# Causal diagonal in five full half steps, shift rows copied by GpSimd, fewer early maxima in the full attention

**Profile.** One profiled execution on the slowest core, in us unless ns is written; L12 is line 12 of the kernel. 1 busy time (PEld: TensorE's weight loads), 2 busy tenths in 40 slices (PEclk: granted clock), 3 DMA queues, 4 the chain that ended last, 5 costly groups with the idle time before them and its releaser, 6 DMA issues. The chain is left out here.

```text
span 1860.1 us, 32237 instructions
## 1 busy us (share of the span) xinstructions
PE 1721.7 (93%) x13312; PEld 812.7 (44%) x13312; DVE 1159.5 (62%) x1566; ACT 1155.4 (62%) x2092; POOL 82.4 (4%) x158
## 2 busy tenths in 40 slices
PE   6899999999998999678999999999999999599999
PEld 3555444333335444334333333333333334467777
DVE  6576787888505111469899999999999852411111
ACT  3447678678883222231888888888888886143443
POOL 3011101000010000110000000000000000000000
PEclk9799999899998999779999999999999999699999
DMA  3100000000000000100000000000000000000000
GB/s 101 64 1 2 1 2 1 1 1 2 1 1 1 0 0 0 53 1 1 1 1 1 2 1 1 2 1 1 1 2 1 1 1 1 10 26 23 11 23 23
DMA packets 16769, 17.15 MB, mean 9 GB/s; under 512 B 2995, under 2 KB 13696, under 8 KB 16128
## 3 DMA queue, kind: packets, MB, share of 16 engines
q1 hardware_dynamic: 16639, 15.32, 2.6%
HBM read 14.26 MB, written 1.05 MB: 8 GB/s over the span
## 5 line engine op out<-in xcount | busy, mean ns | idle before, releaser
L560 DVE TENSOR_REDUCE maxp<-banks 128x2 f32<-128x1024 f32 (+3 forms) x800 | 945.0, 1201 | 194.1 <-PE banks L424 99.3
L540 ACT ACTIVATE probs<-banks 128x512 f32<-128x512 f32 (+3 forms) x1664 | 854.6, 571 | 222.8 <-PE banks L443 202.9
L456 PE MATMUL banks<-probs,V 128*9 128x256 f32 (+3 forms) x6272 | 491.3, 385 | 6.2 <-POOL probs L509 5.7
L443 PE MATMUL banks<-Q,K 64*128 64x512 f32 (+3 forms) x1664 | 449.8, 487 | 28.0 <-ACT Q L525 20.2
L424 PE MATMUL banks<-K,Q 64*128 64x512 f32 (+3 forms) x2232 | 421.7, 406 | 19.1 <-DVE maxp L560 17.5
L443 PEld LDWEIGHTS banks<-Q,K 64*128 64x128 f32 x1664 | 183.7, 186 | 394.6 <-ACT probs L540 306.8
L424 PEld LDWEIGHTS banks<-K,Q 64*128 64x128 f32 x2232 | 218.7, 194 | 71.9 <-DVE maxp L560 52.9
L456 PEld LDWEIGHTS banks<-probs,V 128*9 128x9 f32 x6272 | 93.2, 88 | 253.3 <-ACT probs L540 187.7
L952 DVE SCALAR_TENSOR_TENSOR x<-banks,wts,x 128x128 f32<-128x128 f32 x128 | 36.0, 345 | 196.6 <-PE banks L915 196.6
L940 ACT ACTIVATE work<-banks,eb 128x512 f32<-128x512 f32 x128 | 86.4, 688 | 104.1 <-PE banks L906 101.7
L915 PEld LDWEIGHTS banks<-work 128*128 128x128 f32 x1024 | 118.1, 192 | 11.5 <-issue 11.5
(11 more groups left out here) (126 smaller groups left out, 836.3 us busy)
## 6 DMA issues: line engine op xcount, KB each, us to landing
tables<-in_tables SPq DMA_DIRECT2D x2, 2048.0 KB, 10.2
work<-in_ew SPq DMA_DIRECT2D x16, 256.0 KB, 2.9
flex<-in_h SPq DMA_DIRECT2D x2, 1024.0 KB, 8.4
x<-in_x SPq DMA_DIRECT2D x4, 256.0 KB, 3.8
out<-x SPq DMA_DIRECT2D x4, 256.0 KB, 2.3
cst<-in_consts SPq DMA_DIRECT2D x1, 865.0 KB, 6.1
flex<-in_w SPq DMA_DIRECT2D x3, 256.0 KB, 2.9
flex<-in_w_qk SPq DMA_DIRECT2D x1, 256.0 KB, 6.1
```

Source lines behind the costliest of these rows:

```text
L443: mm = pe.matmul(ebank(e)[:, first:CW], k.K[rows, 2 * g + b, kt * P:(kt + 1) * P], k.Q[rows, n % 3, b, first:CW], start=True, stop=True)
L456: mm = pe.matmul(acc[32 * j:32 * j + HD + 1, low:high], k.V9[:, kt, g * HG + j, :], k.probs[:, slot + j, low:high], start=(kt == 0), stop= ...
L540: act.activation(k.probs[:, HG * (s % 2) + j, first:CW], ebank(e)[:, first:CW], ACT.Exp, scale=scale).then_inc(e_done, 1)
L560: dve.tensor_reduce(dst, src, AX.X, ALU.max).then_inc(m_done, 1)
```

**Starting point.**

| | us |
|---|---|
| time, median of 3 (lowest to highest) | 1871.16 (1868.39 to 1871.88) |
| the profiled execution, its own time | 1862.05 |
| span of its trace | 1860.1 |
| TensorE matmul busy, of the span | 1721.7 (93%) |
| VectorE busy | 1159.5 (62%) |
| ScalarE busy | 1155.4 (62%) |
| GpSimd busy | 82.4 (4%) |

**Computes.**

```python
x = x + _L0_attn_ref(_layernorm(x, axis=-1), ...)   # causal
x = x + _L0_ffn_ref(_layernorm(x, axis=-1), ...)
x = x + _L1_attn_ref(_layernorm(x, axis=-1), ...)   # full
x = x + _L1_ffn_ref(_layernorm(x, axis=-1), ...)

scores = jnp.einsum('bhsd,bhtd->bhst', q, k) / scale
...
attn = jax.nn.softmax(scores.astype(jnp.float32), axis=-1).astype(x.dtype)
out = jnp.einsum('bhst,bhtd->bhsd', attn, v)
```

**Change tried.** The four diagonal steps of a causal unit become three steps of five half steps in all, in which every score bank and every exponential has 512 columns: the first diagonal key block as before; a mixed step with the second (384 columns) and the fourth (128 columns) side by side; and a half step with the third block (256 columns) of two heads side by side in each bank. The ring of `probs` is counted by tile, the maxima are spread evenly over the half steps, and GpSimd masks two column ranges in a mixed half step. ScalarE copies the shift rows from PSUM once, for the first block of heads; GpSimd copies them on within Q for the second block, and the second half step of a unit waits for that. In the full attention 6 of a unit's 32 maxima pairs are formed two units ahead, in place of 12. The repeated passes in the causal layer go from 3, 2, 1, 1 (by chunk of the running unit) to 2, 1, 1, 1, and stay 3 ahead of the first unit of either layer.

```diff
-EXTRA_PASSES = (2, 1, 0, 0)
+EXTRA_PASSES, FIRST_PASSES = (1, 0, 0, 0), 3
...
+    def score_steps(n):
+        c = units[n][0]
+        whole = lambda kt: [[[(j, kt, 0, 0)] for j in (2 * b, 2 * b + 1)] for b in (0, 1)]
+        if not causal:
+            return [whole(kt) for kt in range(T)]
+        first, second, third, fourth = range(TC * c, TC * c + TC)
+        mixed = [[[(j, second, P, 0), (j, fourth, 3 * P, 3 * P)] for j in (2 * b, 2 * b + 1)] for b in (0, 1)]
+        narrow = [[[(half, third, 2 * P, 0), (2 + half, third, 2 * P, 2 * P)] for half in (0, 1)]]
+        return [whole(kt) for kt in range(first + 1)] + [mixed, narrow]
+
+    def diagonal_steps(n):
+        return range(len(score_steps(n)) - 3, len(score_steps(n))) if causal else range(0)
+
+    step_list = [score_steps(n) for n in range(NU)]
+    halves = [[(s, b) for s, step in enumerate(step_list[n]) for b in range(len(step))] for n in range(NU)]
+    exp_list = [(n, s, b, x) for n in range(NU) for s, b in halves[n] for x in (0, 1)]
+    exp_index = {job: number for number, job in enumerate(exp_list)}
+    group_base = [sum(len(step_list[m]) for m in range(n)) for n in range(NU + 1)]
+    prob_tile = lambda n, s, b, x: exp_index[n, s, b, x] % 8
+
...
-    ahead = [len(reductions(n)) * (6 if causal else 3) // 8 for n in range(NU)]
+    def pieces(n, s):
+        for b, half in enumerate(step_list[n][s]):
+            for x, job in enumerate(half):
+                for j, kt, low, at in job:
+                    yield j, kt, low, at, prob_tile(n, s, b, x)
+
+    ahead = [len(reductions(n)) * 3 // (4 if causal else 16) for n in range(NU)]
...
+    shift_at = [len(halves[n]) - (2 if causal else 3) for n in range(NU)]
+    urgent_by = [shift_at[n] - (2 if causal else 1) for n in range(NU)]
...
-        widths = [CW - first_col(n, kt) for kt in range(steps[n]) for _ in (0, 1)]
         costs = [len(reductions(m)[i][1]) * (reductions(m)[i][3] + P) for m, i in todo]
+        number = len(halves[n])
         slots, done = [], 0
-        for slot in range(len(widths)):
+        for slot in range(number):
             enough = 0
-            while enough < len(todo) and sum(costs[:enough]) * sum(widths) < sum(widths[:slot + 1]) * sum(costs):
+            while enough < len(todo) and sum(costs[:enough]) * number < (slot + 1) * sum(costs):
                 enough += 1
             if slot < 2:
                 enough = min(enough, urgent)
-            if slot >= 2 * shift_after[n]:
+            if slot >= urgent_by[n]:
                 enough = max(enough, urgent)
-            if slot == len(widths) - 1:
+            if slot == number - 1:
                 enough = len(todo)
             enough = max(enough, done)
...
+            def scores(n, s, b):
+                g = units[n][1]
+                jobs = step_list[n][s][b]
+                if s == 0 and b == 0:
                     pe.wait_ge(e_done, e_number["shift", n] + 1)
-                mm = pe.matmul(ebank(e)[:, first:CW], k.K[rows, 2 * g + b, kt * P:(kt + 1) * P],
-                               k.Q[rows, n % 3, b, first:CW], start=True, stop=True)
-                mm.then_inc(e_ready, 1)
-
-            def values(n, kt, low, high):
-                g, slot = units[n][1], HG * ((s_base[n] + kt) % 2)
-                if n in masks and kt >= masks[n]:
-                    pe.wait_ge(masked, mask_base(n, kt) + 2)
+                if s == 0 and b == 1:
+                    pe.wait_ge(spread_done, 2 * n + 2)
+                for piece in range(len(jobs[0])):
+                    for x in (0, 1):
+                        e = e_number["scores", n, s, b, x]
+                        j, kt, low, at = jobs[x][piece]
+                        if piece == 0:
+                            wait_bank(e)
+                        block, half = divmod(j, 2)
+                        rows = slice(HALF * half, HALF * half + HALF)
+                        mm = pe.matmul(ebank(e)[:, at:at + CW - low], k.K[rows, 2 * g + block, kt * P:(kt + 1) * P],
+                                       k.Q[rows, n % 3, block, low:CW], start=True, stop=True)
+                        if piece == len(jobs[x]) - 1:
+                            mm.then_inc(e_ready, 1)
+
...
+            def values(n, s, part):
+                g = units[n][1]
+                last = part == "second" or part == "whole"
+                if s in diagonal_steps(n):
+                    pe.wait_ge(masked, masks_done(n, s))
                 else:
+                    pe.wait_ge(e_done, e_number["scores", n, s, 1, 1] + 1)
+                if s == 0:
                     pe.wait_ge(acc_free, n + 1)
+                todo = sorted(pieces(n, s), key=lambda item: (item[1], item[0]))
+                for j, kt, low, at, tile in todo:
+                    middle = (CW - low) // 2
+                    a, z = {"whole": (0, 2 * middle), "first": (0, middle), "second": (middle, 2 * middle)}[part]
+                    end = s == len(step_list[n]) - 1 and last and kt == todo[-1][1]
+                    mm = pe.matmul(acc[32 * j:32 * j + HD + 1, low + a:low + z], k.V9[:, kt, g * HG + j, :],
+                                   k.probs[:, tile, at + a:at + z], start=(s == 0), stop=end)
+                if last:
                     mm.then_inc(pv_done, 1)
 
+            def values_part(n, s, b, of):
+                if s == 0 or s == len(step_list[n]) - 1 and causal or of == 1:
+                    if b == of - 1:
+                        values(n, s, "whole")
                 else:
+                    values(n, s, ("first", "second")[b])
 
...
             build_queries(1)
             for item in first_reductions(0) + last_reductions(0) + first_reductions(1):
-                score_maxima(*item, 1 + EXTRA_PASSES[0])
+                score_maxima(*item, FIRST_PASSES)
             turn_shift(0)
             for n in range(NU):
                 unit(n)
             for b in (0, 1):
-                values_part(NU - 1, steps[NU - 1] - 1, b)
-
-        if causal:
-            @block.gpsimd
-            def _(pool):
-                for n in range(NU):
-                    for kt in range(masks[n], steps[n]):
-                        first = first_col(n, kt)
-                        for b in (0, 1):
-                            slot = HG * ((s_base[n] + kt) % 2) + 2 * b
-                            tile = k.probs[:, slot:slot + 2, first:first + P]
-                            pool.wait_ge(e_done, exp_job(n, kt, 2 * b + 1) + 1)
-                            pool.affine_select(out=tile, in_=tile, compare_op=ALU.is_ge, fill=0.0, base=0,
-                                               pattern=[[0, 2], [1, P]], channel_multiplier=-1).then_inc(masked, 1)
+                values_part(NU - 1, len(step_list[NU - 1]) - 1, b, 2)
+
+        @block.gpsimd
+        def _(pool):
+            def spread_shift(n):
+                pool.wait_ge(e_done, e_number["shift", n] + 1)
+                if n and causal:
+                    pool.wait_ge(masked, masks_done(n - 1, halves[n - 1][shift_at[n - 1]][0]))
+                for half in (0, 1):
+                    pool.tensor_copy(k.Q[shift_rows(half), n % 3, 1, :], k.Q[shift_rows(half), n % 3, 0, :]
+                                     ).then_inc(spread_done, 1)
+                    pool.wait_ge(spread_done, 2 * n + half + 1)
+
+            def mask_probs(n, s, b):
+                jobs = step_list[n][s][b]
+                tile = prob_tile(n, s, b, 0)
+                tiles = k.probs[:, tile:tile + 2, :]
+                pool.wait_ge(e_done, e_number["scores", n, s, b, 1] + 1)
+                if [at for _, _, _, at in jobs[0]] == [0, 2 * P]:
+                    parts = [tiles.rearrange("p x (i w) -> p (x i) w", i=2)[:, :, 0:P]]
+                else:
+                    parts = [tiles[:, :, at:at + P] for _, _, _, at in jobs[0]]
+                for part in parts:
+                    pool.affine_select(out=part, in_=part, compare_op=ALU.is_ge, fill=0.0, base=0,
+                                       pattern=[[0, part.shape[1]], [1, P]], channel_multiplier=-1).then_inc(masked, 1)
+
+            spread_shift(0)
+            for n in range(NU):
+                for h, (s, b) in enumerate(halves[n]):
+                    if s in diagonal_steps(n):
+                        mask_probs(n, s, b)
+                    if h == shift_at[n] and n + 1 < NU:
+                        spread_shift(n + 1)
 
...
-                    rows = slice(HALF * half + SHIFT_ROW, HALF * half + HALF)
-                    copy = act.activation(k.Q[rows, n % 3, :, :],
-                                          ebank(e)[rows, :].unsqueeze(1).to_broadcast([HALF - SHIFT_ROW, 2, CW]), ACT.Copy)
+                    copy = act.activation(k.Q[shift_rows(half), n % 3, 0, :], ebank(e)[shift_rows(half), :], ACT.Copy)
                 copy.then_inc(e_done, 1)
 
             take_queries(0)
             take_queries(1)
             take_shift(0)
             for n in range(NU):
```

(110 more changed lines are left out.)

**Estimate beforehand.** TensorE was taken to set the pace inside both attentions, and VectorE alone at the full attention's start; 16 (shift) + 15 (passes) + 5 (maxima pairs, net) + 2 (exponentials) - 5 (masks) = 33 us, so 1838 us, range 1810 to 1866.

**Effect.** Faster: a run takes 3.9% less time than it did.

The changed kernel took 1796.70 us (median of 4, 1793.48 to 1800.41), the kernel before 1869.78 us in the same comparison: a ratio of 0.9613, 95% interval 0.9586 to 0.9640, or 73.1 us.

A forecast was written before the change was run, and what follows sets the result against it.

The forecast's parts named there:

- The failed step: Causal diagonal: six exponentials fewer per unit free ScalarE, mostly not the limit, for 2 us; mask waits take back 5 us.
- The masks: Mixed diagonal step: values wait for two selects of 0.41 us a half step, only one half step between; 5 us lost.
- The shift: Shift copies between exponentials: two cost 1.2 in place of 2.0 us, removing most of TensorE's 0.67 us a unit; 16 us.
- The repeated passes: Chunks 0 and 1: each pair loses a pass, 32 us of TensorE, but VectorE takes over as limit; 15 us.
- the adverse case that was forecast: Early causal units: TensorE pauses, its clock falls over some 100 us; with mask waits, near 1890 us; slower had chance 0.11.
- The six maxima pairs: Full attention's start, VectorE alone busy: six pairs fewer give 7 us; they return in the second last unit for 2 us.

**Why the prediction was right in direction and wrong in size.**

The largest single part of the measured gain, and the main cause of the miss, is the layout of the causal diagonal, which the prediction had counted as a loss. With the old layout alone put back (four steps in eight half steps, with 512, 384, 256 and 128 columns, and the maxima spread by those widths) the kernel took 1823.9 us in place of 1796.7: of the 73 us the layout is worth 27 by these times and 31 to 34 by ratio to the kernel before.

- **The failed step: the diagonal as +2 us for six exponentials fewer, and -5 us for longer waits on masks.** It priced the half steps by ScalarE's instructions and by the masks, and gave TensorE's own work there no term, without a reason. ScalarE was rightly not the limit: with the new layout and 16 exponentials a unit's diagonal the kernel took 1799.5 us, and a unit of chunk 2 29.66 us against 29.62. But a half step costs TensorE time whatever its width. A pair of score matmuls of 128 columns takes 0.33 us and one of 384 columns 0.46, while both side by side in one half step take 0.50; counted to the start of what follows, they take 0.26 and 0.28 us apart and 0.35 together. The Trainium skill's page "TensorEngine Tiling (Array Packing)", under Key Properties, says that changing the tiling mode drains TensorE; scores and values here use different tilings (64 rows by 128 columns and 128 by 9), which fits, but no run here measured the drain by itself.
- **The masks went the other way.** The prediction took back 5 us because the mixed step needs two selects with one half step between. In the old layout the values wait as well, in four steps a unit instead of three: with the shift already on GpSimd, TensorE is idle 0.69 us of a 9.68 us diagonal stretch with the old layout, all of it behind masks, and 0.18 of 7.63 with the new one. With the old layout and the masks left out, a unit of chunk 2 fell from 31.27 to 30.43 us, and the new layout takes it to 29.62. So about half of the gain on the diagonal is the wait over exponential, mask and value product. The other half is TensorE's own work, in three half steps and 16 value matmul instructions fewer a unit, and no run tells these two apart.
- **The shift: forecast 16 us, measured 23 to 26.** With both copies on ScalarE again the kernel took 1819.4 us. The mechanism was right and the size was off: the term was taken from TensorE's recorded idle time, 0.67 us a unit. A unit of the full attention takes 43.26 us with both copies there and 42.38 without. That is all of what ScalarE gave up, 2 x 1.017 - 2 x 0.589 = 0.86 us, and a third of it was recorded not as idle but as busy time (42.42 against 42.10 us for the same 386 matmuls). A causal unit gains only 0.5. Together that is some 20 us; what lies above it is not traced to the shift.
- **The repeated passes: forecast 15 us, measured about 8.** With the old number of passes the kernel took 1803.2 us. Chunk 1 is 8.1 us longer so; a pass of a pair costs TensorE 0.17 us there and not the estimated 0.3, for which the prediction showed no row, so that the 108 pairs of chunks 0 and 1 have 18 us to give and not 32. Chunk 0 gained only 1 us, and there the adverse case that was forecast, a fall of the clock, did occur in small: the changed kernel's mean granted clock in chunk 0 is 0.80, and 0.91 with the old passes. At the two levels of 1.2 and 2.4 GHz that is 40% of its time at the lower one in place of 18%. But fewer passes do not bring this about by themselves: with the exponentials split, chunk 0 kept 0.90 with the fewer passes and took 61.76 us in place of 67.36. What decides it stays open.
- **The six maxima pairs: forecast 7 us less 2, and the traces show nearly that.** They were not put back alone. The start of the full attention took 56.05 us before and 49.17 in the run with both shift copies back on ScalarE, where the shift cannot be what was gained: 6.9 us. The second last unit took 42.7 us before and 44.3 to 45.6 in the runs with six pairs fewer ahead, so 1.6 to 2.9 us came back there, some of it at a lower clock, and 0.8 us more in the last unit (35.8 before, 36.6 after).

With the measured shift and passes in place of the forecast ones the sum would have come to 33 to 36 us, hardly another number: one was too low and the other too high, and that they cancel was luck. Of the 40 us that the forecast lacked, the diagonal is 30 to 37: a gain of 27 to 34 us in place of a loss of 3. The parts add up to some 61 to 73 us of the 73; that they simply add was not tested, and some 8 us of the whole go with a higher granted clock in three units of chunks 2 and 3 (1.00 in place of 0.88 to 0.92), which no run traces to one part of the change.

**What to carry to other kernels.**

Price a short pipeline step by what it costs at any width: compare the same group of instructions at two widths in the rows (here 0.33 us at 128 columns, 0.46 at 384), look also at when the next group starts, and count steps and waits before columns. When work is taken off an engine that another waits for, take the saved time of that engine as about the most that can be gained, and do not trust the idle time recorded on the one that waits, since a part of the wait can be recorded as busy: here 0.86 us saved gave 0.88 in a unit of the full attention, with 0.56 of it recorded as idle, and 0.5 in a causal one. And read the limit of a stretch from that stretch: over the first unit of chunk 2 TensorE was idle for 1.5 of 31.8 us before the change, and 1.3 of that lay on the diagonal.

**What the runs showed of the hardware.**

The recorded duration of an activation is not the time that the next one waits for it. Two exponentials of 512 columns are 597 ns long each but start 494 ns apart (medians) in the trace of the changed kernel; splitting four diagonal exponentials into 384 + 128 and two into 256 + 256 raised the summed durations but ScalarE's busy time on the diagonal by only 0.38 us. The Trainium skill's page "ScalarE: Activation LUTs", in the section "What ACT_TABLE_LOAD costs", says that back-to-back ACTIVATEs overlap by about 93 ns; the trace agrees nearly, with 597 - 494 = 103 ns. The recorded duration of matmuls does not tell it either: four score matmuls of a half step, recorded as 0.50 to 0.52 us long, were followed by maxima matmuls of the same 64 by 128 form 0.35 us after their start, and by matmuls of the 128 by 128 form after 0.43. GpSimd's copy of 32 rows of 512 took 608 ns, as long as ScalarE's copy from PSUM at 589 ns, and its mask of four blocks of 128 in one instruction 634 ns against 406 for two blocks.
